# Own sums of two tiles in each of TensorE's column groups, and three more gather tiles on TensorE

**Profiler page.** The page is one execution under the profiler, slowest core; times in us unless marked ns, Lnnn a source line. Parts: engine busy times, 40 slices in busy tenths (PEclk is TensorE's granted clock), DMA queues, the critical chain, the costliest instruction groups (busy, mean ns, idle before and its releaser), DMA issues.

```text
span 5153.8 us, 115111 instructions
## 1 busy us (share of the span) xinstructions
PE 4832.8 (94%) x36104; PEld 3935.4 (76%) x36105; DVE 4482.3 (87%) x7165; ACT 3171.3 (62%) x5259; POOL 3810.9 (74%) x4023
## 2 busy tenths in 40 slices
PE   6999999999999999999769999999999999999996
PEld 4788887878788778788547777777787777877774
DVE  8989888888888889888749898999899898998995
ACT  4666666666666666666336666666666665666662
POOL 7777777777777777777667777777777777777773
PEclk9999999999999999999879999999999999999997
DMA  6121212121212122221111111111111111111110
GB/s 158 44 62 44 62 44 62 46 61 49 58 48 58 46 61 52 55 56 50 45 42 44 52 38 52 37 52 50 41 52 38 52 37 53 49 41 52 38 46 17
DMA packets 197960, 263.27 MB, mean 51 GB/s; under 512 B 95806, under 2 KB 166257, under 8 KB 184526
## 3 DMA queue, kind: packets, MB, share of 16 engines
q1 hardware_dynamic: 62205, 216.89, 12.7%
q0 software_dynamic: 128192, 33.07, 6.5%
q10 hardware_dynamic: 7026, 6.21, 0.5%
HBM read 195.96 MB, written 54.92 MB: 49 GB/s over the span
## 4 chain that ended last, share of the span: by engine, by line
PE 37%; POOL 21%; issue 19%; DVE 11%; DMA 8%; DVEq 2%; ACT 2%; POOLq 0%; ACTq 0%; SPq 0%
PE ps_all L749 21%; POOL xg L562 21%; PE ps_all L761 5%; DVE shared L1181 4%; DMA xg<-h_rows,idx 4%; PE ps_all L751 3%; DMA xg<-in_x,idx 3%; DVE fan L1136 3%; PE ps_all L736 3%; PE ps_all L784 2%; PE ps_all L774 2%; PE ps_all L805 1%; ACT src_hot L630 1%; DVE xg L1189 1%; DVE shared L1159 1%
## 5 line engine op out<-in xcount | busy, mean ns | idle before, releaser
L749 PE MATMUL ps_all<-parts,src_hot 128*128 128x448 f32 x13536 | 3215.2, 373 | 50.8 <-DVE shared L1181 37.5
L749 PEld LDWEIGHTS ps_all<-parts,src_hot 128*128 128x128 f32 x13536 | 2506.4, 189 | 361.8 <-issue 144.6
L562 POOL DMA_INDIRECT xg<-in_x,idx x2027 | 1923.4, 949 | 625.2 <-issue 590.2
L562 POOL DMA_INDIRECT xg<-h_rows,idx x1979 | 1872.5, 946 | 614.8 <-issue 573.3
L630 ACT ACTIVATE src_hot<-keys,neg_key 128x384 fp32r<-128x384 int16 (+1 forms) x3072 | 1618.1, 599 | 934.9 <-PE ps_all L751 926.6
L1136 DVE TENSOR_TENSOR fan<-xg,ps_all 128x1280 f32<-128x1280 f32 x784 | 1159.7, 1479 | 349.1 <-DMA xg<-h_rows,idx 171.6
L1181 DVE TENSOR_TENSOR shared<-ps_all,at_hot 128x448 f32<-128x448 f32 x2256 | 1294.5, 612 | 113.4 <-PE ps_all L751 104.5
L1189 DVE TENSOR_REDUCE xg<-shared 128x48 f32<-128x1344 f32 (+1 forms) x768 | 1169.4, 1523 | 76.1 <-DVE shared L1181 1.9
L634 ACT ACTIVATE src_hot<-src_hot 128x1536 fp32r<-128x1536 f32 (+1 forms) x768 | 1122.9, 1462 | 72.3 <-ACT src_hot L630 4.0
L751 PE MATMUL ps_all<-parts,src_hot 128*128 128x448 f32 x2256 | 826.8, 366 | 0.0
L761 PE MATMUL ps_all<-fan,h_sb 128*32 128x160 f32 x12544 | 601.7, 310 | 209.0 <-DVE fan L1136 197.1
(11 more groups left out here) (126 smaller groups left out, 1621.9 us busy)
## 6 DMA issues: line engine op xcount, KB each, us to landing
keys<-key_d SPq DMA_DIRECT2D x96, 768.0 KB
h_d<-h_sb SPq DMA_DIRECT2D x49, 1056.0 KB
h_sb<-h_d SPq DMA_DIRECT2D x49, 1056.0 KB
xg<-in_x,idx POOLq DMA_INDIRECT x2027, 2.3
xg<-h_rows,idx POOLq DMA_INDIRECT x1979, 2.3
ef<-in_ef_t SPq DMA_DIRECT2D x49, 420.0 KB
acc_all<-agg_t SPq DMA_DIRECT2D x1, 3161.0 KB
idx<-in_src_tiles SPq DMA_DIRECT2D x98, 32.0 KB
```

The costliest lines, as they stand in the source:

```text
L562: pool.indirect_dma_start(out=xg[:, buf, at, 0:C], out_offset=None, in_=rows_of, in_offset=bass.IndirectOffsetOnAxis(ap=idx[:, buf, at:at ...
L749: pe.matmul(ps_g[j], src_hot[:, k % 2, kb, j * P:(j + 1) * P], parts[:, m * WHOLE + kb, :], start=(kb == 0 and m == 0), stop=False)
```

**Old kernel.**

- time, median of 3 runs: 5156.37 us (5153.57 to 5160.65)
- profiled execution: its own time: 5155.98 us
- profiled execution: span of its instructions: 5153.8 us
- busy, TensorE matmul (PE): 4832.8 us, 94%
- busy, TensorE weight load (PEld): 3935.4 us, 76%
- busy, VectorE (DVE): 4482.3 us, 87%
- busy, GpSimd (POOL): 3810.9 us, 74%
- busy, ScalarE (ACT): 3171.3 us, 62%
- chain of waits that ended last: PE 37%, POOL 21%, issue 19%, DVE 11%, DMA 8%
- mean granted TensorE clock: 0.981 of full speed

**Reference program.**

```python
w = relu(edgefeats @ fnet_w1 + fnet_b1) @ fnet_w2 + fnet_b2     # 400000 x 256
W = w.reshape(-1, nc, nc)
inv_deg = 1.0 / maximum(segment_sum(ones, edge_dst), 1.0)
for _ in range(2):
    xj = hx[edge_src]                                           # the gather
    m = einsum('ei,eio->eo', xj, W)
    agg = segment_sum(m, edge_dst, num_segments=n_nodes) * inv_deg[:, None]
    hx = gru_cell(agg, hx, ...)
out = layernorm(x + hx)
```

**Modification.**

- A destination one-hot is kept for pairs of tiles, in rows of 32 (two tiles of ten lanes, twelve lanes of zeros). An own sum multiplies the 32 columns of one pair with the rows of that pair alone, and writes 32 output partitions: the four pairs of eight tiles go to the four column groups. A superblock has two calls of 16 small matmuls in place of five calls of one or two larger ones.
- Only a 2x2 block is left to cut, so VectorE takes the first half with one scale by a mask and adds the second with one scalar_tensor_tensor, twice a superblock, in place of five multiplies and five reduces. The partitions 0 to 79 of what follows (`agg_sb`, `agg_t`, `place`, `slot_of`) become 0 to 127.
- The one-hots leave the shared buffer for one of their own; a fourth PSUM bank and a fourth slot for picked rows are added, the latter in the shared buffer.
- `BY_PE`: 24 of 64 tiles in round one and 26 of 64 in round two are made by TensorE, four in steps 3 and 7 of round two.
- The branch for destinations outside the window waits for the superblock's products, as its scratch now lies in `fan`.

```diff
-BY_PE = ((2, 3, 3, 3, 3, 3, 3, 3), (3, 3, 3, 3, 3, 3, 3, 3))
+BY_PE = ((3, 3, 3, 3, 3, 3, 3, 3), (3, 3, 3, 4, 3, 3, 3, 4))
-OWN_OF = ((0, (0,)), (0, (1,)), (0, (2, 3)), (1, (0, 1)), (1, (2, 3)))
+DUO = 2
+DUOS = TQ // DUO
+ROW32 = 32
...
-        hot_sb = shared[:, 3000:3000 + TSETS * BPS * GROUP].rearrange("p (j b t n) -> p j b t n", j=TSETS, b=BPS, n=WIN)
+        hot_sb = sb("hot_sb", [P, TSETS, BPS, DUOS, ROW32])
...
-        ps_g = [ps_all[:, b * BANK:b * BANK + AR * C] for b in (3, 6, 5)]
+        ps_g = [ps_all[:, b * BANK:b * BANK + AR * C] for b in (3, 6, 5, 2)]
...
-            def own_sums(rnd, sup, buf, n):
-
-                j, blocks = OWN_OF[n]
+            def own_sums(rnd, sup, buf, j):
+
                 ca = CA if rnd == 0 else C
                 pe.wait_ge(s_hot_sb, sup * HPS + (j + 1) * STEPS_OF)
-                wait_pos(pe, s_own_cut, len(OWN_OF) * sup + n)
-                for u, b in enumerate(blocks):
-                    last = pe.matmul(ps_own[n][:, u, 0:TQ * ca], hot_sb[:, j, b].rearrange("p t n -> p (t n)"),
-                                     xg[:, buf].rearrange("p (j t b) c -> p j b t c", j=TSETS, b=BPS)[:, j, b, :, 0:ca],
-                                     start=True, stop=True)
+                wait_pos(pe, s_sums, TSETS * sup + j - 1)
+                tiles = xg[:, buf].rearrange("p (j q u b) c -> p j b q u c", j=TSETS, q=DUOS, u=DUO)
+                for b in range(BPS):
+                    for q in range(DUOS):
+                        last = pe.matmul(ps_own[j][q * ROW32:(q + 1) * ROW32, b, 0:DUO * ca], hot_sb[:, j, b, q, :],
+                                         tiles[:, j, b, q, :, 0:ca], start=True, stop=True)
                 last.then_inc(s_own, 1)
...
                 for j in range(TSETS):
-                    last = pe.matmul(ps_agg[0:GROUP, j * BPS * C:(j + 1) * BPS * C],
-                                     agg_sb[:, j * GROUP:(j + 1) * GROUP], fold[:], start=True, stop=True)
+                    last = pe.matmul(ps_agg[:, j * BPS * C:(j + 1) * BPS * C],
+                                     agg_sb[:, j].rearrange("p q w -> p (q w)"), fold[:], start=True, stop=True)
...
-                                own_sums(rnd, sup - 1, 1 - buf, 3)
+                                own_sums(rnd, sup - 1, 1 - buf, 1)
                                 aggregate(sup - 1)
                             if k == 2:
-                                pe.wait_ge(s_agg_sb, sup)
-                                own_sums(rnd, sup - 1, 1 - buf, 4)
+                                pe.wait_ge(s_sums, TSETS * sup)
                                 turn(sup - 1)
-                        if k in (4, 5):
-                            if k == 4:
-                                wait_pos(pe, s_agg_t, sup)
-                            elif not is_first(i, par):
-                                pe.wait_ge(s_add, (sup - 1) * BPS + 2)
-                            own_sums(rnd, sup, buf, k - 4)
-                        if k in (4, 5) and not is_first(i, par):
-                            scatter(rnd, sup - 1, 1 - buf, k - 4)
+                            if k in (4, 5):
+                                scatter(rnd, sup - 1, 1 - buf, k - 4)
                         if k == 6:
                             if not is_first(i, par):
                                 pe.wait_ge(s_add, sup * BPS)
-                            own_sums(rnd, sup, buf, 2)
+                            own_sums(rnd, sup, buf, 0)
...
-                dve.tensor_tensor(mine, ps_own[n][:, :, 0:TQ * ca].rearrange("g u (t c) -> g u c t", c=ca),
-                                  mask[:].unsqueeze(1).unsqueeze(1).to_broadcast([GROUP, many, ca, TQ]),
-                                  ALU.mult).then_inc(s_own_cut, 1)
-                dve.wait_ge(s_own_cut, count + 1)
-                dve.tensor_reduce(agg_t[:, buf].rearrange("g (b j) c -> g j b c", j=TSETS)[:, j, blocks[0]:blocks[-1] + 1, C:C + ca],
-                                  mine, AX_X, ALU.add).then_inc(s_sums, 1)
+                dve.tensor_scalar(mine, first, mask[:, 0:1], None, ALU.mult).then_inc(s_own_first, 1)
+                dve.wait_ge(s_own_first, TSETS * sup + j + 1)
+                dve.scalar_tensor_tensor(out=mine, in0=second, scalar=mask[:, 1:2], in1=mine, op0=ALU.mult,
+                                         op1=ALU.add).then_inc(s_sums, 1)
...
-                        if k in (5, 6, 7):
-                            keep_own(rnd, sup, buf, k - 5)
+                        if k == 7:
+                            keep_own(rnd, sup, buf, 0)
...
-                        if k in (1, 3) and not is_first(i, par):
-                            keep_own(rnd, sup - 1, 1 - buf, 3 + k // 2)
+                        if k == 1 and not is_first(i, par):
+                            keep_own(rnd, sup - 1, 1 - buf, 1)
                         if k > 0:
                             if not is_last(i):
-                                pick_rows(rnd, s + 1, k - 1, (2,))
+                                pick_rows(rnd, s + 1, k - 1, (2, 3))
```

**Outcome.** Change in run time: -2.2%.

| | before | after |
|---|---|---|
| time, median | 5156.41 us (5153.57 to 5160.65, 8 runs) | 5043.13 us (5040.84 to 5046.81, 8 runs) |
| ratio after to before, 95% interval | | 0.978 [0.9769, 0.979] |
| span of the profiled execution | 5153.8 us | 5040.8 us |
| PE busy | 94% | 97% |
| DVE busy | 87% | 88% |

What follows compares the result with a forecast made beforehand. GpSimd's gathers and TensorE were taken as nearly full; afterwards TensorE needs 0.3 and 0.6 us more a superblock, less about 0.4 us for hidden tails, about 5 us in all: 5160 us, range 5095 to 5230 us.

Steps and rivals of the forecast that it cites:

- What bounds the kernel before: GpSimd issues gathers about 1.25 us apiece without gap, 51.4 and 50.0 us a superblock; TensorE idles only 1.1 and 2.2 us.
- What a moved tile costs TensorE: Each tile moved from GpSimd's gathers costs TensorE 1.42 us: plus 1.42 us a superblock in round one, 2.84 in round two.
- GpSimd stops being the limit: One gather fewer in round one and two in round two free GpSimd 1.25 and 2.5 us a superblock.
- What the own sums give back: On TensorE, old own sums take 1.7 to 2.3 us a superblock, the new about 1.9 us at 30 ns an instruction.
- tails that the next instruction hides: About 0.4 us a superblock taken off TensorE's busy time, leaving minus 0.1 and plus 0.2 us in the two rounds.
- it stays below TensorE: VectorE goes from ten own-sum instructions a superblock to four, gets a 0.61 us pick per added tile, and remains below TensorE.
- small matmuls that overlap fully across column groups: Faster case for the new own sums on TensorE: with full overlap the time ends near 5100 us.

**Why the prediction was wrong.**

The forecast was 5160 us, practically no change, with 5095 to 5230 us as the range; measured were 5043.13 us, a ratio of 0.978 [0.9769, 0.979]. The kernel works through 49 superblocks of 64 tiles in each round, and the source rows of a tile come from GpSimd's indirect gathers or from TensorE's one-hot matmuls.

- **What bounds the kernel before: right.** It was read from the profile that GpSimd issues a gather every 1.25 us without pause, 41 and 40 in a superblock, and that TensorE idles only 1.1 and 2.2 us in one. With the new own sums alone and the old shares of tiles the time was 5149.62 us, a ratio of 0.999 [0.9981, 1.0]: GpSimd kept its pace, and what was freed became waiting.
- **What a moved tile costs TensorE: right.** It was put at 1.42 us for seven matmuls, and that is the distance of two tiles on the timeline before and after. With one tile moved in round one and the old own sums kept, round one took 51.3 us a superblock, which is what the forecast has for round one with nothing saved; TensorE's busy time rose by 0.8 us only, and the kernel took 5148.19 us. The forecast also had it that GpSimd stops being the limit, and it did: its waits for TensorE's products went from 64.4 to 146.1 us.
- **What the own sums give back: the step that failed.** The old ones were put at 1.7 to 2.3 us a superblock on TensorE, and the five calls took 2.1 and 2.3 us. The new ones were put at 30 ns for each of 64 recorded instructions, 1.9 us, "nearly nothing saved". They take 12 ns each, 0.8 us. The 30 ns came from the products (the matmuls of the hidden features with the spread rows), which also have weights of 32 columns and, in the kernel, also go through the four column groups in turn; they take 43 ns an instruction, but stream 160 columns, and the cut for 34 columns was far too small. 30 ns would have been near the truth only without the alternation: with the same matmuls ordered so that four in a row use the same 32 columns of the array, an instruction takes 26 ns, a call 0.84 instead of 0.39 us, and the kernel 5111.65 us.
- **The term that was mis-sized, in the sum.** The forecast took 51.3 and 50.2 us a superblock for TensorE after the change, with nothing saved by the own sums. 1.3 and 1.5 us less on 48 superblocks of each round are 134 us, which would give about 5026 us; measured are 50.7 and 48.4 us and 5043 us. Round two agrees with that within 0.3 us; round one is 0.7 us longer. The forecast took off 0.4 us in either round for tails that the next instruction hides. Without that its terms and the measured saving give 50.4 and 49.1 us, and TensorE was busy 50.5 and 48.2 us a superblock: nothing was hidden in round one and 0.9 us in round two. Why they differ is not shown.
- **VectorE: right that it stays below TensorE, wrong to leave it at that.** It loses 2.6 us of own sums a superblock and gets the picks and reduces of the moved tiles. After the change it waits only 49.1 us in 2150 us of round two for TensorE's rows, 1.1 us a superblock. With two of its instructions made twice, 2.3 us a superblock, the kernel took 5134.79 us, 92 us of the 113 us gone. So the moved tiles also needed the time that VectorE got back, in round two above all.
- **The range.** The forecast named small matmuls that overlap fully across column groups as a case, and put it at about 5100 us, near the range's lower end of 5095 us. That case came true, but it was put too high: by the forecast's own terms, with 0.8 us for the new calls, it gives about 5026 us. The measured time lies 52 us below the range.

The main cause of the gain: the small matmuls in alternating column groups free 1.3 to 1.5 us a superblock on TensorE, and the 2x2 cut frees 2.6 us on VectorE; three gathers of 1.25 us each, one in round one and two in round two, move from GpSimd onto that time and onto the 1.1 and 2.2 us that TensorE idled. Neither half was seen to do it alone: the own sums without the tiles measured 0.999, and one tile in round one without the own sums 0.9988 [0.9978, 0.9997]; together 0.978. The two tiles of round two without the new own sums were not run. TensorE's granted clock does not make the gain: in the stretch of round two it was 1.00 (2.4 GHz) before and after; in that of round one it was 0.99 before and 1.00 after, and with the tile alone it was 1.00 too, at 51.3 us a superblock. TensorE carries the time afterwards (91% of the chain of waits, 2144 of 2150 us busy in a stretch of round two), with VectorE close under it in round two. With 0.88 us a superblock put back on TensorE by the order alone the kernel lost 69 us, and with the own sums issued three times it took 5266.42 us, although part of that loss is waiting at issue, for which no run shows the reason.

On the pace of the small matmuls the Trainium skill, in "TensorEngine Tiling (Array Packing)", Key Properties, says that different tiles of the array can load weights and multiply in parallel; this case agrees, with 12 ns an instruction in alternating groups against 26 ns in one. The Trainium skill's page "TensorE: Matmul & The Clock Gate", Back-to-back issue gap, puts the isolated gap between matmuls of up to 64 columns at about 60 cycles, a floor of some 25 ns. The 26 ns of four in a row in one group agree with that; the 12 ns in alternating groups lie below it, and the measurement decides.

**What to carry to other kernels.**

When two engines share a job and both run nearly full, time freed on one pays only as far as work is moved onto it: price a change and the new split together, and ask of every third engine that the moved work touches how much it can still take. Don't price a small matmul from one that streams five times as many columns: here 43 ns at 160 columns went with 12 ns at 34. And order the loops so that matmuls that follow each other write different groups of 32 partitions, which here took 12 ns in place of 26.

**What the hardware showed that was not expected.**

- 32 instructions with weights of 128x32 and 34 columns streamed took 0.39 us with the four column groups in turn and 0.84 us with four in a row in one group.
- Eleven copies of 0.23 us on VectorE, each waited for by VectorE itself, cost 254 us over 98 superblocks, 0.8 us a superblock in round one and 4.4 us in round two, and came with 248 us of waits at VectorE's additions to the window, which hardly wait otherwise. Two larger instructions made twice, 2.3 us, cost 0.6 and 1.2 us. The reason for those waits was not found.
- With the own sums issued three times TensorE had waits of up to 5.6 us at issue, 58 us in two rows.
